# Second layer: the matrix G computed transposed, with the normalized tokens stationary and the key features moving

## The diff under test

The ones now stand in the last of the 128 columns of a copy of xn, `xg`; the weights are changed in the routing stage so that the result stays the same: since the normalized features of a token sum to zero, the last row of the value weights is subtracted from all rows (`w_vrel`). G is computed transposed, `xg` stationary and `phi_k` moving, 512 columns at a time, in two banks; the result is already in the form that the product with `w_vo` takes. Row 127 of it holds the key sums, and eight transfers on the queue of SyncE write it as a column, `kcol`. ScalarE makes `xg`. VectorE normalizes ahead of the first expert tile. Some buffers of the second layer share memory.

```diff
 # routing
+            then(dve.tensor_tensor(w_vrel[:], w_t[:, 16:24, :], w_t[:, 16:24, D - 1:D].broadcast_to([P, 8, D]),
+                                   ALU.subtract))
...
 # layer 1, sync
+                if exists(b):
+                    wait_first(sp, mem["own_sp"], s_gtsb, b, 2, 2, 2 * NB)
+                    wait(sp, s_ksum, b, 1, 0, NB)
+                    for j in range(PAIRS):
+                        sp.dma_start(kcol[:, j:j + 1], gt_sb[D - 1:D, j, :].unsqueeze(2)).then_inc(s_kcol, 16)
...
 # tensor
-                        for j in range(i * PER_BANK, min((i + 1) * PER_BANK, PAIRS)):
-                            c = (j - i * PER_BANK) * (D + 2)
-                            for t in range(NT):
-                                last = pe.matmul(ps[:, OUT + i, c:c + D + 2], phi_k[:, t, tile(j)], xn3[:, t, :],
-                                                 start=(t == 0), stop=(t == NT - 1))
+                        cols = slice(i * 512, (i + 1) * 512)
+                        for t in range(NT):
+                            last = pe.matmul(ps[:, OUT + i, :], xg[:, t, :], phi_k[:, t, cols],
+                                             start=(t == 0), stop=(t == NT - 1))
...
-                    for i in range(2):
-                        for j in range(4):
-                            last = pe.transpose(ps[:, OUT + i, tile(j)], g_sb[:, 4 * i + j, 0:D], ident[:])
-                        last.then_inc(s_gt, 1)
...
 # scalar
-                        act.copy(g_sb[:, i * PER_BANK:i * PER_BANK + pairs, :], ...
+                        act.copy(gt_sb[:, 4 * i:4 * i + 4, :],
+                                 ps[:, OUT + i, :].rearrange("p (j c) -> p j c", j=4)).then_inc(s_gtsb, 1)
...
+                if exists(b + 1):
+                    wait(act, s_xn3, b, 1, 2, NB)
+                    if exists(b):
+                        wait(act, s_g, b, G_BANKS, G_BANKS, G_BANKS * NB)
+                    act.copy(xg[:, :, 0:D - 1], xn3[:, :, 0:D - 1]).then_inc(s_xg, 1)
                 expert_tile(b, 0)
-                if exists(b):
-                    for i in range(2):
-                        wait(act, s_gt, b, 2, i + 1, 2 * NB)
-                        wait(act, s_kv, b, 2, 0, 2 * NB)
-                        act.copy(gt_sb[:, 4 * i:4 * i + 4, :], ...
...
 # vector: the four tensor_scalar of xn3 move ahead of experts_tile(b, 0)
...
 # gpsimd
-                    wait(pool, s_gsb, b, G_BANKS, G_BANKS, G_BANKS * NB)
+                    wait(pool, s_kcol, b, 16 * PAIRS, 16 * PAIRS, 16 * PAIRS * NB)
                     wait(pool, s_n, b, 1, 0, NB)
-                    pool.tensor_tensor(ksum[:, :, 0:8], g_sb[:, :, D:D + 1].broadcast_to([P, PAIRS, 8]), own_head[:],
+                    pool.tensor_tensor(ksum[:, :, 0:8], kcol[:].unsqueeze(2).broadcast_to([P, PAIRS, 8]), own_head[:],
                                        ALU.mult).then_inc(s_ksum, 1)
```

More of the change, by code:

```diff
@@ L194, in layer0_attention @@
         s_kz_zero = sem("s_kz_zero")
-        s_half_set = sem("s_half_set")
         s_bn, s_bn2 = sem("s_bn"), sem("s_bn2")
@@ L547, in _ @@
             act.wait_ge(s_w, 16 * 9)
-            act.wait_ge(s_half_set, 1)
             act.activation(rsum[:, 0:1], minus_half[:, 0:1], ACT.Exp).then_inc(s_tab, 1)
@@ L723, in body @@
                                               pad[:, :, :, MAXROW_HI].bitcast(F32), ALU.subtract).then_inc(s_mcut, 1)
-            dve.memset(minus_half[:], -0.5).then_inc(s_half_set, 1)
+            dve.memset(minus_half[:], -0.5).then_inc(mem["own_dve"], 1)
             dve.memset(v_pk[:], 0.0).then_inc(s_set, 1)
@@ L795, in body @@
                                                ALU.pow).then_inc(s_rstd2, 1)
-            pool.wait_ge(s_half_set, 1)
             first_rstd(-2)
@@ L834, in routing @@
         starts = sb("starts", [P, TILES, E0])
+        w_vrel = sb("w_vrel", [P, 8, D])
         slots_f = sb("slots_f", [P, E0])
@@ L844, in routing @@
         s_f = sem("s_f")
-        s_fa, s_fd = sem("s_fa"), sem("s_fd")
+        s_fa, s_fd = sem("s_fa"), mem["own_dve"]
         s_score = mem["own_act"]
@@ L859, in _ @@
                         pair = (bank - 4) * 2 + c
-                        last = pe.matmul(ps[:, bank, 2 * P * c:2 * P * (c + 1)], w_t[:, 16 + pair, :],
+                        if pair == 0:
+                            pe.wait_ge(s_d, 1)
+                        last = pe.matmul(ps[:, bank, 2 * P * c:2 * P * (c + 1)], w_vrel[:, pair, :],
                                          w_out1[:, pair, :], start=True, stop=True)
@@ L1277, in sem @@
             return ctx.enter_context(nc.semaphore(name))
-        stage = sb("stage1", [P, 2, FFN_TILES * P])
-        spread_stage = sb("spread_stage", [P, PAIRS + FFN_TILES - 1, P])
+        silu = sb("silu", [P, 2, SEQ])
+        h = sb("h1", [P, FFN_TILES, SEQ])
+        h_flat = h[:].rearrange("p i n -> p (i n)")
+        stage = h_flat[:, 0:2 * FFN_TILES * P].rearrange("p (a n) -> p a n", a=2)
+        spread_stage = silu[:].rearrange("p a (j n) -> p (a j) n", n=P)
+        spread_e_stage = h_flat[:, 2 * FFN_TILES * P:(3 * FFN_TILES - 1) * P
+                                ].rearrange("p (i n) -> p i n", n=P)
         w_gate = sb("w_gate1", [P, 2, FFN_TILES * P], F32R)
@@ L1300, in layer1 @@
         rstd3, rstd4 = sb("rstd3", [P, NT]), sb("rstd4", [P, NT])
-        xn3 = sb("xn3", [P, NT, D + 2])
+        xn3 = sb("xn3", [P, NT, D])
+        xg = sb("xg", [P, NT, D])
         x3_hi, x3_lo = sb("x3_hi", [P, SEQ], F32R), sb("x3_lo", [P, SEQ], F32R)
@@ L1304, in layer1 @@
         phi_q = sb("phi_q", [P, PAIRS, SEQ])
-        g_sb = sb("g_sb", [P, PAIRS, D + 2])
+        kcol = sb("kcol", [P, PAIRS])
         gt_sb = sb("gt_sb", [P, PAIRS, P])
@@ L1312, in layer1 @@
         ksum = sb("ksum", [P, PAIRS, LOG_ROWS])
-        norm = sb("norm", [P, SEQ])
+        norm = attn_t
         inv = sb("inv", [P, SEQ])
@@ L1326, in layer1 @@
         comb = sb("comb", [P, NT, P], F32R)
-        comb_t = sb("comb_t", [P, SEQ], F32R)
-        silu = sb("silu", [P, 2, SEQ])
-        h = sb("h1", [P, FFN_TILES, SEQ])
+        comb_t = x3_lo[:]
         ps = ctx.enter_context(nc.psum_tensor("ps1", [P, 8, 512], F32))
-        G_BANKS, PER_BANK = 3, 3
+        G_BANKS = 2
         OUT, DOWN, NORM, ROUTE = 4, 5, 6, 7
@@ L1340, in layer1 @@
         s_kps, s_k, s_qps, s_q = sem("c_kps"), sem("c_k"), sem("c_qps"), sem("c_q")
-        s_g, s_gsb, s_gt, s_gtsb = sem("c_g"), sem("c_gsb"), sem("c_gt"), sem("c_gtsb")
+        s_g, s_gtsb, s_kcol = sem("c_g"), sem("c_gtsb"), sem("c_kcol")
+        s_xg = sem("c_xg")
         s_kv, s_kva = sem("c_kv"), sem("c_kva")
@@ L1406, in _ @@
             for dst, name in ((stage[:, 0], "w_gate1"), (stage[:, 1], "w_up1"), (w_rt_stage[:], "router1"),
-                              (w_down[:], "w_down1"), (spread_stage[:, 0:PAIRS], "spread"),
-                              (spread_stage[:, PAIRS:], "spread_e"), (low[:], "low"), (iota[:], "iota1"),
+                              (w_down[:], "w_down1"), (spread_stage, "spread"),
+                              (spread_e_stage, "spread_e"), (low[:], "low"), (iota[:], "iota1"),
                               (own_head[:], "own_head"),
@@ L1450, in expert_tiles @@
                         wait(pe, s_ct, f, 1, 1, NB)
-                        pe.matmul(bank, spread_e[:, i - 1, :], comb_t[:], start=True, stop=True).then_inc(s_cb, 1)
+                        pe.matmul(bank, spread_e[:, i - 1, :], comb_t, start=True, stop=True).then_inc(s_cb, 1)
                     gate_or_up(b, "up", i)
@@ L1506, in body @@
                     wait(pe, s_k, b, 8, 8, 8 * NB)
+                    wait(pe, s_xg, b, 1, 1, NB)
                     for i in range(G_BANKS):
@@ L1509, in body @@
                             wait(pe, s_x4, b, 1, 0, NB)
-                        elif i == 1:
+                        else:
                             wait(pe, s_xo, b, 1, -1, NB)
-                        else:
-                            wait(pe, s_norm, b, 1, 0, NB)
-                        for j in range(i * PER_BANK, min((i + 1) * PER_BANK, PAIRS)):
-                            c = (j - i * PER_BANK) * (D + 2)
-                            for t in range(NT):
-                                last = pe.matmul(ps[:, OUT + i, c:c + D + 2], phi_k[:, t, tile(j)], xn3[:, t, :],
-                                                 start=(t == 0), stop=(t == NT - 1))
+                        cols = slice(i * 512, (i + 1) * 512)
+                        for t in range(NT):
+                            last = pe.matmul(ps[:, OUT + i, :], xg[:, t, :], phi_k[:, t, cols],
+                                             start=(t == 0), stop=(t == NT - 1))
                         last.then_inc(s_g, 1)
@@ L1526, in body @@
                 expert_tiles(b, (0,))
-                if exists(b):
-                    wait(pe, s_gsb, b, G_BANKS, G_BANKS, G_BANKS * NB)
-                    for i in range(2):
```

(40 more changed lines are left out.)

## What the kernel has to compute

```python
def _L1_attn_ref(x, W_qkv, RF, W_out, b_out):
    qkv = x @ W_qkv
    q, k, v = jnp.split(qkv, 3, axis=-1)
    ...
    phi_q = _phi(q, RF)          # relu(q @ RF), 16 heads of 64
    phi_k = _phi(k, RF)
    kv = jnp.einsum('bhnr,bhnd->bhrd', phi_k, v)
    out = jnp.einsum('bhnr,bhrd->bhnd', phi_q, kv)
    k_sum = phi_k.sum(axis=2)
    normalizer = jnp.einsum('bhnr,bhr->bhn', phi_q, k_sum)[..., None] + STAB
    out = out / normalizer
    ...
    out = out @ W_out + b_out
```

## The kernel as it stood

| | before |
|---|---|
| time, median of 3 runs | 1943.6 us (1939.25 to 1946.06) |
| profiled execution, its own time | 1944.9 us |
| its span | 1943.2 us |
| busy: TensorE / VectorE / ScalarE / GpSimd | 1794.4 / 1364.1 / 987.9 / 653.2 us |
| G matmuls (L1517), all turns | 118.5 us |
| mean granted TensorE clock | 0.979 |

### One profiled run, no edit

One profiled execution on the slowest core, in us unless ns is written; L12 is line 12 of the kernel. 1 busy time (PEld: TensorE's weight loads), 2 busy tenths in 40 slices (PEclk: granted clock), 3 DMA queues, 4 the chain that ended last, 5 costly groups with the idle time before them and its releaser, 6 DMA issues. The chain is left out here.

```text
span 1943.2 us, 41787 instructions
## 1 busy us (share of the span) xinstructions
PE 1794.4 (92%) x11920; PEld 1326.9 (68%) x11920; DVE 1364.1 (70%) x3338; ACT 987.9 (51%) x1887; POOL 653.2 (34%) x825
## 2 busy tenths in 40 slices
PE   3999999999999999968999869999999999999996
PEld 2565665566556665547899857777777777777775
DVE  6888888888888888747644346666666666666665
ACT  1555555555555555535444335555555555555552
POOL 2222222222222222216666533333333333333311
PEclk9999999999999999979999979999999999999998
DMA  2561122221222222205533300000000000000000
GB/s 87 151 198 55 58 65 65 65 62 61 64 65 65 65 65 65 91 1 173 184 90 90 94 28 7 12 11 11 11 11 11 11 11 11 11 11 11 11 6 11
DMA packets 106335, 105.52 MB, mean 54 GB/s; under 512 B 13576, under 2 KB 76424, under 8 KB 106024
## 3 DMA queue, kind: packets, MB, share of 16 engines
q1 hardware_dynamic: 102184, 96.44, 16.6%
q0 software_dynamic: 4096, 8.40, 1.4%
HBM read 58.58 MB, written 46.14 MB: 54 GB/s over the span
## 5 line engine op out<-in xcount | busy, mean ns | idle before, releaser
L523 ACT ACTIVATE probs<-ps_b 128x512 f32<-128x512 f32 (+1 forms) x704 | 364.1, 561 | 346.6 <-PE ps_b L336 339.2
L639 DVE TENSOR_REDUCE neg_part<-ps_a 128x4 f32<-128x512 f32 x640 | 407.6, 684 | 29.3 <-PE ps_a L315 27.7
L778 POOL TENSOR_SCALAR_AFFINE_SELECT probs<-probs 128x512 f32<-128x512 f32 x256 | 163.7, 640 | 564.0 <-ACT probs L523 564.0
L315 PE MATMUL ps_a<-k_z,q_pk 128*128 128x512 f32 x640 | 314.6, 495 | 10.5 <-DVE neg_part L639 10.5
L336 PE MATMUL ps_b<-q_max,k_z 128*128 128x512 f32 (+3 forms) x1024 | 287.3, 336 | 6.4 <-ACT probs L523 5.8
L336 PEld LDWEIGHTS ps_b<-q_max,k_z 128*128 128x128 f32 x1024 | 182.7, 189 | 72.2 <-ACT probs L523 51.3
L352 PE MATMUL ps_o<-probs,v_pk 128*32 128x512 f32 (+3 forms) x2048 | 191.8, 446 | 0.0
L315 PEld LDWEIGHTS ps_a<-k_z,q_pk 128*128 128x128 f32 x640 | 123.4, 193 | 52.1 <-DVE neg_part L639 33.8
L1517 PE MATMUL ps<-xn,phi_k 128*128 128x130 f32 x1024 | 118.5, 276 | 0.0
L1517 PEld LDWEIGHTS ps<-xn,phi_k 128*128 128x128 f32 x1024 | 116.0, 191 | 0.1
L1398 POOL TENSOR_TENSOR qn_lo<-phi_q,qn_hi 128x512 fp32r<-128x512 f32 x64 | 93.8, 1478 | 63.1 <-ACT qn_hi L1615 61.9
(11 more groups left out here) (287 smaller groups left out, 3988.5 us busy)
## 6 DMA issues: line engine op xcount, KB each, us to landing
k_z<-k_scratch SPq DMA_DIRECT2D x256, 48.0 KB
q_pk<-q_scratch SPq DMA_DIRECT2D x256, 48.0 KB
k_scratch<-kq_hi SPq DMA_DIRECT2D x32, 256.0 KB, 2.9
q_scratch<-kq_hi SPq DMA_DIRECT2D x32, 256.0 KB, 3.1
x_sorted<-zeros SPq DMA_DIRECT2D x12, 512.0 KB, 4.8
x_in<-x_sorted SPq DMA_DIRECT2D x24, 256.0 KB, 2.8
y_sorted<-y_go SPq DMA_DIRECT2D x24, 256.0 KB, 2.4
k_scratch<-kq_lo SPq DMA_DIRECT2D x16, 256.0 KB, 2.9
```

What stands on the lines that cost most here:

```text
L315: pe.matmul(bank, q_pk[:, ga, s * P:(s + 1) * P], k_z[:, ga, :, kb * P:(kb + 1) * P], start=kb > s, stop=True, skip_group_check=True).then ...
L523: act.activation(probs[:, s % 2, h0:h0 + heads, 0:n], ps_b[score_bank(B_BANKS, UNITS, g, u)][:, 0:heads * n].rearrange("p (h c) -> p h c", ...
L639: dve.tensor_reduce(neg_part[:, ga % 2, s, :, kb], ps_a[score_bank(A_BANKS, BLOCKS, ga, k)][:].rearrange("p (h c) -> p h c", h=GH), AX.X, ...
L778: pool.affine_select(out=diag, in_=diag, compare_op=ALU.is_ge, fill=0.0, base=0, pattern=[[0, GH], [-1, P]], channel_multiplier=1).then_in ...
```

## On the chip

Change in run time: +1.4%.

The changed kernel takes 1970.9 us (median of 4 runs, 1968.3 to 1972.9) against 1944.8 us for the kernel before: ratio 1.0142, 95% interval 1.0121 to 1.0162. It is slower by about 26 us.

What follows compares the result with a forecast made beforehand. Turns were taken as nearly all TensorE work, with G to the normalizer also hanging on ScalarE's queue. 1943.6 - 3 + 6 to 8 gave about 1947 us, leaned to 1949 for late writes; range 1932 to 1976.

Steps and rivals of the forecast that it cites:

- the issue time in the key-sum chain: Second layer, from G's end to the key sums: eight issues of 0.43 us on one queue, ready at 12.9 us.
- The 128 pieces of 4 B: Key-sum transfers: if the scattered 4-byte writes land later than the small load did, each us costs 16 us.
- the first turn: Second layer's first turn: no expert tiles cover the chain of the key sums, so it loses about 4 us.
- The terms outside the steady turns: Losses in the second layer's opening turn, the routing stage and the prologue, entered in the sum as 6 to 8 us.
- the subtraction: Routing stage: subtracting the last row of the value weights adds 1 to 2 us.
- the extra copy: Prologue: one more copy adds 0.6 us.
- most of what TensorE saves is lost before the normalizer: Second layer: TensorE's work shrinks 1.2 to 1.5 us a turn, but a steady turn gains only 0 to 0.3 us.
- the work saved: TensorE in the second layer: 1.2 to 1.5 us less work a turn, 20 us or so in all.
- G itself changes little: G's matmuls: 16 instructions of 512 columns for 64 of 130 save 0.1 to 0.5 us, ending at about 7.0.

## Review

### Why the prediction was right about the direction and short in the size

The prediction gave slower the largest chance and named 1949 us; the kernel takes 1970.9 us, inside the range of 1932 to 1976 us, but with a loss of 26 us where 5 was the likeliest case.

**The main cause: eight small transfers issued one behind the other.** The key sums, which came out of the matrix G as an extra column, are now a row, and eight transfers on one queue turn the row into columns. They begin only when the second half of G has been copied. Eight issues take 4.98 us, the last lands 2 us behind its issue, and TensorE stands idle 1.37 us in a steady turn waiting for the result; a turn takes 50.28 instead of 48.94 us. With four of the eight issued after the first half of G, and nothing else changed, a turn took 48.83 us and the kernel 1947.8 instead of 1970.9 us. With the transfers left out it took 1943.6 us, level with the kernel before (1941.9 us beside these two).

**The step that failed: the issue time in the key-sum chain.** The prediction added 7.0 us (G's end), 0.6 (copy), seven issues at 0.43, 1.9 (landing) and 0.4 (GpSimd and hand-over) to 12.9 us, "just ready in time" for a normalizer at 13.1 to 13.4 us. Measured: the second copy ends 7.74 us after G's start, the first issue begins 0.10 later, the last 4.37 later, landing takes 2.1 and the rest 0.33, together 14.64 us. Copy, landing and GpSimd were right to 0.2 us. The issues were 0.62 us apart instead of 0.43, which makes 1.36 us over seven. The 0.43 us came from a load from memory, and was the length of one issue, not the distance between two. The trace of the kernel before shows such loads 0.47 us apart, and it also has four transfers from one on-chip buffer to another, the kind that was added here (the timeline's loads, then the transfers by tile, in ns as least, median, most):

```profile
3.79 0.43 SPq L239 DMA_DIRECT2D b_kq<-in_b_kq  x1
4.26 0.43 SPq L239 DMA_DIRECT2D b_v<-in_b_v  x1
...
L293 SPq DMA_DIRECT2D k_z<-ones_row x4: 610/624/877, 16.4 to 18.6; - x4
```

With 0.62 us, the median of these four, for each of the seven the sum would have been 14.2 us, 0.8 to 1.1 us late. What sets the issue time is not shown: stores of 256 KB from on-chip buffers to memory took 0.54 to 0.66 us in the first layer (`k_scratch<-kq_hi`) and 0.38 to 0.41 us behind the sorted experts (`y_sorted<-y_go`). The chain had been placed against the need with 0.2 to 0.5 us to spare, so nearly the whole error landed on TensorE, once a turn.

The 128 pieces of 4 B, which the prediction named as the risk, were not it: they landed in 2.0 us, the small load of before in 1.9, and with transfers that each write one whole row an issue still took 0.59 us and the kernel 1970.6 us.

**Mis-sized with it: the first turn.** About 4 us were expected where no expert tiles cover the chain; it was 7.3 us (49.72 - 42.42). The normalizer began 5.9 us later than before (14.73 instead of 8.82 us after G's start), by the same issue times. TensorE was idle 7.70 us ahead of it, and its granted clock was lower afterwards (0.72 over 6.4 us, where the kernel before had 0.99), so that the normalizer's matmuls took 3.63 instead of 1.93 us. Those 1.7 us had no term in the sum. The terms outside the steady turns, 4 us here, 1 to 2 for the subtraction and 0.6 for the extra copy, also make 5.6 to 6.6 us, not the 6 to 8 that were added.

**Right: most of what TensorE saves is lost before the normalizer.** The removed transposes (1.04 us) and the shorter G (0.31 us) are 1.35 us of matmul rows in each turn; the prediction left 0 to 0.3 us of it and put TensorE's arrival at the normalizer at 13.1 to 13.4 us. With half of the transfers issued early it arrives at 13.25 us (13.45 before), and a turn takes 48.83 us, 48.86 us with none of them, against 48.94 us: 0.1 us gained. Up to the first expert tile the gain is real, 7.35 us from G's start instead of 7.64. From there to the normalizer the stretch took 5.9 us where it had taken 5.8 with the transposes in it. Its main points, in the kernel before (G starts at 1528.05, the normalizer at 1541.50) and with half of the transfers early (1530.10 and 1543.35), are the first matmul of the first and of the second tile's gate, the first spread, and the up matmul behind it:

```profile
1535.69 0.45 PE L1428 MATMUL ps<-x_hi,w_gate 128*128 128x512 f32 x1
...
1537.93 0.47 PE L1428 MATMUL ps<-x_hi,w_gate 128*128 128x512 f32 x1
...
1539.40 0.40 PE L1451 MATMUL ps<-comb_t,spread_e 128*128 128x512 f32 x1
...
1539.64 0.39 PE L1428 MATMUL ps<-x_hi,w_up 128*128 128x512 f32 x1
```

```profile
1537.44 0.45 PE L1441 MATMUL ps<-x_hi,w_gate 128*128 128x512 f32 x1
...
1538.90 0.39 PE L1441 MATMUL ps<-x_hi,w_gate 128*128 128x512 f32 x1
...
1540.80 0.50 PE L1464 MATMUL ps<-x_lo,spread_e 128*128 128x512 f32 x1 [0.34 <-ACT silu L1609]
...
1541.53 0.50 PE L1441 MATMUL ps<-x_hi,w_up 128*128 128x512 f32 x1 [0.22 <-DVE h L1713]
```

Between the first two points the missing transposes save 0.78 us (1.46 instead of 2.24). By the spread 0.43 us are lost again (1.90 instead of 1.47), where TensorE waits for the first SiLU, and by the up matmul another 0.49 us (0.73 instead of 0.24), where it waits for VectorE's product of that SiLU; the matmul behind each wait lasts 0.50 us instead of 0.39 to 0.40. Moving the new copy behind the SiLUs on ScalarE took 0.41 us off this stretch, nearly all of it at the first wait (1.51 instead of 1.90 us to the spread), which shows that ScalarE's order was the cause there. The second wait stayed at 0.22 us. In that kernel the first product ends 3.63 us after the first gate matmul, in the kernel before 3.62 us: TensorE, rid of the transposes, seems to come too early for it. This second cause is read from the timelines and was not tested. What was mis-sized is the work saved: TensorE's busy time fell by 0.6 us in a steady turn and 6.1 us in all, not by 1.2 to 1.5 and some 20 us, partly since other matmul rows grew longer (the four small ones behind G, `ps<-ident_r,comb`, from 0.64 to 0.96 us).

**Right: G itself changes little.** Sixteen instructions of 512 columns take 7.11 us where 64 of 130 took 7.42. About 7.0 us were expected. A quarter of the weight loads gives little, since the 64 loads of before, 7.25 us of busy time, ran beside the matmuls.

On landing the Trainium skill, page "DMA: Bandwidth & Descriptors", section "Anatomy of one DMA — SWDGE (gpsimd) path", has for transfers that GpSimd issues a fixed part of about 2.0 us each, most of it the confirmation of the last write. The traces here are of another queue, SyncE's, and come out near it: 2.0 us with 128 pieces of 4 B, 1.7 us with one row. For the GpSimd path the same section of the Trainium skill puts the sequencer's dispatch at about 50 ns and calls descriptor generation "small, variable". On SyncE's queue the profile shows 0.60 us for which each issue holds up the next, and here the measurement decides.

### What to carry to other kernels

A transfer on the way to the next matmul costs its landing once, but its issue time as often as there are transfers: count transfers, not bytes or pieces, and start the ones whose data is ready. The Trainium skill, page "DMA: Bandwidth & Descriptors", section "Rules for kernel authors", says to issue early and wait late; here that alone, for half of the transfers, gave back all but 0.3 of the 1.4% lost. When a chain is expected just in time, take the price of its repeated step from rows of the same kind (same source and destination), start to start, or treat the margin as zero. And work taken off the busiest engine is worth only what the next engine in line is ready for: ask which wait it runs into.

### What the runs showed of the hardware

- An issue on SyncE's queue took 0.43 us for the loads from memory of 1 to 64 KB at the kernel's start (0.47 us from one to the next), and 0.59 to 0.60 us for a transfer of 512 B inside the core, whether it wrote 128 partitions of 4 B or one row. Four transfers of 16 KB inside the core took 0.61 to 0.88 us.
- After 7.70 us of idle time the granted TensorE clock was 0.72 over the next 6.4 us and 16 matmuls took 3.63 us; after 4.90 us idle (half of the transfers early) they took 3.61 us; after 1.05 us idle (no transfers) 1.92 us.
- G's eight full-precision matmuls of 128x512 are sixteen instructions and take 7.11 us at a granted clock of 1.00, one instruction every 0.43 us.
